# Attention sums divided where they lie, rows' places counted on GpSimd, and a new order of the last batches

**Profile.** The page is one execution under the profiler, slowest core; times in us unless marked ns, Lnnn a source line. Parts: engine busy times, 40 slices in busy tenths (PEclk is TensorE's granted clock), DMA queues, the critical chain, the costliest instruction groups (busy, mean ns, idle before and its releaser), DMA issues.

```text
span 459.9 us, 9231 instructions
## 1 busy us (share of the span) xinstructions
PE 323.8 (70%) x2149; PEld 287.5 (63%) x2149; DVE 309.9 (67%) x1257; ACT 244.4 (53%) x869; POOL 170.2 (37%) x243
## 2 busy tenths in 40 slices
PE   0811998969596979779850320499999999999600
PEld 0710776758485757557640220499999999999600
DVE  0698926879686979796878668256666666666344
ACT  1353603474748282846483410278787878888600
POOL 4000000000000361718167766046676767666700
PEclk9985899999888888998875555599999999999955
DMA  4999996999997999986531112222222222222189
GB/s 100 383 420 422 391 358 205 382 427 421 384 386 314 376 364 356 388 305 224 190 93 47 46 46 77 58 54 67 74 69 69 69 69 69 69 69 70 41 256 297
DMA packets 40641, 97.82 MB, mean 213 GB/s; under 512 B 5922, under 2 KB 28704, under 8 KB 32160
## 3 DMA queue, kind: packets, MB, share of 16 engines
q1 hardware_dynamic: 36112, 87.94, 52.6%
q0 software_dynamic: 4496, 9.52, 5.9%
HBM read 85.29 MB, written 12.14 MB: 212 GB/s over the span
## 4 chain that ended last, share of the span: by engine, by line
PE 52%; DVE 17%; ACT 12%; issue 5%; DMA 5%; SPq 4%; POOL 3%; POOLq 0%; DVEq 0%; ACTq 0%
PE ps L651 15%; PE ps L660 14%; PE ps L539 14%; DVE mask L952 4%; PE ps L551 4%; POOL disp L475 3%; DMA x<-in_x_rows 3%; SPq L416 2%; ACT ta L772 2%; PE ps L642 2%; PE ps L566 2%; ACT te L789 1%; ACT L794 1%; ACT L786 1%; ACT vec L792 1%
## 5 line engine op out<-in xcount | busy, mean ns | idle before, releaser
L539 PE MATMUL ps<-mask,g 128*128 128x512 f32 x448 | 121.5, 429 | 26.8 <-DVE mask L952 26.8
L539 PEld LDWEIGHTS ps<-mask,g 128*128 128x128 f32 x448 | 91.0, 208 | 50.6 <-DVE mask L952 31.1
L460 POOL TENSOR_TENSOR still<-nhalf 128x1 f32<-128x1 f32 x80 | 20.8, 260 | 234.3 <-DVE slot L1298 188.8
L874 ACT ACTIVATE hT<-ps,b1c 128x128 f32<-128x128 f32 x288 | 82.1, 376 | 2.8 <-PE ps L651 2.8
L952 DVE TENSOR_SCALAR mask<-raw 128x2048 fp32r<-128x2048 int32 x64 | 77.0, 1220 | 4.0 <-PE ps L539 2.6
L651 PE MATMUL ps<-xsT,w1c 128*128 128x128 f32 x576 | 79.0, 282 | 0.0
L483 POOL DMA_INDIRECT planes<-ys,yid x72 | 74.0, 1028 | 12.0 <-issue 10.1
L660 PE MATMUL ps<-w2c,hT 128*128 128x128 f32 x576 | 75.8, 275 | 0.0
L475 POOL DMA_INDIRECT disp<-xrow,slot x64 | 69.0, 1077 | 18.3 <-issue 17.5
L651 PEld LDWEIGHTS ps<-xsT,w1c 128*128 128x128 f32 x576 | 72.5, 198 | 0.1
L660 PEld LDWEIGHTS ps<-w2c,hT 128*128 128x128 f32 x576 | 70.1, 192 | 0.0
(11 more groups left out here) (223 smaller groups left out, 463.7 us busy)
## 6 DMA issues: line engine op xcount, KB each, us to landing
raw<-in_adjT SPq DMA_DIRECT2D x64, 1024.0 KB, 8.4
xs<-disp SPq DMA_DIRECT2D x72, 65.0 KB, 1.9
w<-in_w SPq DMA_DIRECT2D x2, 2048.0 KB, 8.5
yplane<-planes SPq DMA_DIRECT2D x16, 256.0 KB, 4.5
x<-in_x_rows SPq DMA_DIRECT2D x4, 512.0 KB, 9.6
xT<-in_xT SPq DMA_DIRECT2D x4, 512.0 KB, 10.0
out<-x SPq DMA_DIRECT2D x8, 256.0 KB, 4.1
planes<-ys,yid POOLq DMA_INDIRECT x72
```

The costliest lines, as they stand in the source:

```text
L539: m = mmul(ps[par][:], g[:, k, HALF * h + a, :], edges[:, a], start=(h == 0 and a == 0 and k == 0), stop=(h == 1 and a == HALF - 1 and k = ...
L874: m = act.activation(hT[:, j % 4, k * P:(k + 1) * P], ps[j % 4][:, k * P:(k + 1) * P], ACT.Gelu, bias=b1c[:, j % 4, k:k + 1])
```

**Old kernel.**

| what | us |
|---|---|
| median of 3 runs (lowest to highest) | 460.04 (459.62 to 460.25) |
| the profiled execution's own time / its span | 461.7 / 459.9 |
| PE / DVE / ACT / POOL busy in the span | 323.8 / 309.9 / 244.4 / 170.2 |
| DVE `mask` (L952), 64 instructions: busy, mean of one | 77.0, 1.220 |
| indirect DMAs into `disp` (L475), 64: busy, mean of one | 69.0, 1.077 |
| chain of waits: idle of GpSimd ahead of the last batch's indirect DMAs | 4.16 |
| loads of the planes at the end: 16 of 256 KB, median from issue to landing | 4.5 |
| stretch from 435 to 460 us (planes in, sum, out): length, mean DMA rate | 25, 257 GB/s |

**Task.**

```python
x = x + gnn(layernorm(x), adj)        # block 1
x = x + ffn(layernorm(x))             # block 2

# gnn: h = features of each row;  e = h @ a1 + (h @ a2).T
att = softmax(where(adj > 0, e, -9e15), axis=1)   # a row without a neighbour: plain mean of h
emb = proj(elu(att @ h))
out = expmap0(sigmoid(logmap0(emb)))

# ffn: 8 experts, each row goes to its two best
top_w, top_i = top_k(x @ Wg + bg, 2);  top_w = softmax(top_w)
out = sum over the two: top_w * (gelu(x @ W1[e] + b1[e]) @ W2[e] + b2[e])
```

**Modification.**

- The sums stay in PSUM: VectorE takes only the reciprocals of the weights there, and ScalarE scales from PSUM. The copy out of PSUM is gone, and so is the predicated copy for rows without neighbours: ScalarE forms `alone` (1 where the weight is 0) and TensorE adds `alone` x `hsum` into the same PSUM region.
- The four-instruction computation of the rows' places moves from VectorE to GpSimd, which issues the indirect DMAs; VectorE only copies the prefix counts out of PSUM.
- The 32-step sum of `x` on TensorE (`sum_x`) is issued before TensorE waits for `g`, not between the two halves of the first batch.
- ScalarE's LayerNorm root (`deviation`) comes directly behind the eviction; VectorE's `norm_scale` comes between masks 4 and 5, and mask 7 comes ahead of `elu`.
- After the last batch the steps are in another order.
- Rows are numbered so in the planes that a partition's rows lie together: a load of a plane reads 4 rows (2 KB) in a run instead of one (512 bytes).

```diff
-                    src = planes[k * N + c * FCH * P:k * N + (c + 1) * FCH * P, :].rearrange("(t p) d -> p t d", p=P)
+                    src = planes[k * N:(k + 1) * N, :].rearrange("(p t) d -> p t d", t=NT)[:, FCH * c:FCH * c + FCH, :]
...
-            st.did(pool.iota(ia[:, 0:NT], pattern=[[P, NT]], base=0, channel_multiplier=1))
+            st.did(pool.iota(ia[:, 0:NT], pattern=[[1, NT]], base=0, channel_multiplier=NT))
...
+            def place(b):          # GpSimd
+                st, par = Steps(pool, s_plc, PL * b), b % XR
+                pool.wait_ge(s_pre, b + 1)
+                st.did(TTp(out=rowid[:], in0=prefix[:, 0:GB * E].rearrange("p (k e) -> p k e", e=E),
+                           in1=run[:].unsqueeze(1).to_broadcast([P, GB, E]), op=ALU.add))
+                st.settle()
+                TTp(out=run[:], in0=run[:], in1=prefix[:, GB * E:GB * E + E], op=ALU.add).then_inc(s_run, 1)
+                st.step(TTp(out=pick[:].rearrange("p (c k) e -> p c (k e)", c=TOP), in0=onehot[:].rearrange("p c k e -> p c (k e)"),
+                           in1=rowid[:].rearrange("p k e -> p (k e)").unsqueeze(1).to_broadcast([P, TOP, GB * E]), op=ALU.mult))
+                for w in (4, 2):
+                    st.step(TTp(out=pick[:, :, 0:w], in0=pick[:, :, 0:w], in1=pick[:, :, w:2 * w], op=ALU.add))
+                st.step(TTp(out=slotf[:], in0=pick[:, :, 0], in1=pick[:, :, 1], op=ALU.add))
...
+                pool.tensor_copy(slot[:, par], slotf[:]).then_inc(s_sl, 1)
...
             for b in range(NB):
                 if b == NB - 3:
                     padding_rows()
+                place(b)
                 pool.wait_ge(s_sl, b + 1)
+                pool.wait_ge(s_gwt, b + 1)
...
+            pe.wait_ge(s_al, 1)    # TensorE, ahead of the wait for s_flag
+            for t in range(NT):
+                m = mmul(ps[5][0:1, 0:D], vec[:, 15, t:t + 1], x[:, t, :], start=(t == 0), stop=(t == NT - 1))
+            m.then_inc(s_u, 1)
...
             def rows_of_sums(b, par):
                 pe.wait_ge(s_ev, b + 1)
-                if not (isinstance(b, int) and b < 1):
-                    pe.wait_ge(s_pf, b)
+                pe.wait_ge(s_ub, 3)
+                pe.wait_ge(s_e2, b)
                 for k in range(GB):
-                    m = mmul(ps[2 + k // 2][:, k % 2 * G:k % 2 * G + G], oT[:, par, k * P:(k + 1) * P], wpost[:],
-                             start=True, stop=True)
+                    sums = ps[2 + k // 2][:, k % 2 * G:k % 2 * G + G]
+                    mmul(sums, oT[:, par, k * P:(k + 1) * P], wpost[:], start=True, stop=False)
+                    m = mmul(sums, alone[0:1, k * P:(k + 1) * P], hsum[0:1, :], start=False, stop=True)
                 m.then_inc(s_po, 1)
...
             def evict(b, par):
                 act.wait_ge(s_at, 2 * b + 2)
+                act.activation(alone[0:1, :], ps[par][0:1, :], ACT.Relu, scale=-ALONE, bias=ones[0:1, 0:1])
                 act.activation(oT[:, par, :], ps[par][:], ACT.Copy).then_inc(s_ev, 1)
...
-                    st.did(act.activation(ta[:, k, :], tk[:, k, 0:D], ACT.Copy, scale=bv[:, 28, k:k + 1]))
+                    st.did(act.activation(ta[:, k, :], ps[2 + k // 2][:, k % 2 * G:k % 2 * G + D], ACT.Copy, scale=bv[:, 28, k:k + 1]))
...
             def batch(c):          # ScalarE
                 evict(c, c % 2)
+                if c >= 2:
+                    deviation(c - 2)
                 if c >= 1:
                     sigmoid(c - 1)
...
                 elu_exp(c)
-                if c >= 2:
-                    deviation(c - 2)
...
-            def take(b):
...
+            def divide(b):         # VectorE
                 v.wait_ge(s_po, b + 1)
-                v.tensor_copy(tk[:, 0:2, :].rearrange("p k g -> p (k g)"), ps[2][:, 0:2 * G]).then_inc(s_tk, 1)
-                v.tensor_copy(tk[:, 2:4, :].rearrange("p k g -> p (k g)"), ps[3][:, 0:2 * G]).then_inc(s_pf, 1)
...
+                v.wait_ge(s_e2, b)
+                for i in range(2):
+                    v.reciprocal(bv[:, 28, 2 * i:2 * i + 2],
+                                 ps[2 + i][:, 0:2 * G].rearrange("p (k g) -> p k g", g=G)[:, :, D]).then_inc(s_e1, 1)
...
+            def copy_prefix(b):
                 v.wait_ge(s_pr, b + 1)
...
+                v.tensor_copy(prefix[:], ps[6][:, 0:(GB + 1) * E]).then_inc(s_pre, 1)
...
                 make_mask(b, 4)    # VectorE, batch(b), c = b - 1
+                if c >= 2:
+                    norm_scale(c - 2)
                 make_mask(b, 5)
-                take(c)
-                divide(c, elu_steps(c))
+                divide(c)
                 make_mask(b, 6)
                 if c >= 1:
                     exp_bound(c - 1)
-                if c >= 2:
-                    norm_scale(c - 2)
+                make_mask(b, 7)
                 elu(c)
                 if c >= 1:
                     exp_root(c - 1, est)
-                make_mask(b, 7)
...
             choice1(o, och)        # VectorE, behind the last batch
             choice2(o, och)
+            gate_weights(o, och)
+            copy_prefix(o)
             norm_scale(n)
...
-            gate_weights(o, och)
-            place(o)
             choice1(n, nch)
...
+            log_roots(l, lst)
+            log_scale(l)
             residual(m, mst)
-            log_roots(l, lst)
             variance(m)
-            log_scale(l)
+            exp_bound(l)
             norm_scale(m)
             rows_by_dve(m)
+            exp_root(l, est)
             copy_by_dve(m)
-            exp_bound(l)
+            residual(l, est)
             choice1(m, mch)
-            exp_root(l, est)
             choice2(m, mch)
             gate_weights(m, mch)
-            place(m)
-            residual(l, est)
+            copy_prefix(m)
             variance(l)
```

More of the change, by code:

```diff
@@ L33 @@
 LN_EPS = 1e-5
+ALONE = 1e30
 THETA_MIN = float(np.float32(1.0 + 1e-7))
@@ L131, in gnn_moe_kernel @@
         cmpb = at("cmpb", [P, SLOTS, E], F32, MASK + 62656)[:]
+        tabs = at("tabs", [P, 2, SLOTS], F32, MASK + 64960)
         spare = at("spare", [P, SPARE, ROW], F32, SCR)[:]
@@ L164, in gnn_moe_kernel @@
         sqj = sb("sqj", [P, 4, D], BF16)
-        tk = sb("tk", [P, GB, G])
-        alone = sb("alone", [P, GB, 1], U32)
+        tk = sb("tk", [P, 2, G])
+        alone = sb("alone", [1, QW])
         ta = sb("ta", [P, GB, D])
@@ L186, in gnn_moe_kernel @@
         both = sb("both", [P, GB * E], BF16)
+        prefix = sb("prefix", [P, (GB + 1) * E])
         run = sb("run", [P, E])
@@ L195, in gnn_moe_kernel @@
         padrow = sb("padrow", [P, E], I32)
-        tabs = sb("tabs", [P, 3, SLOTS])
         tabi = sb("tabi", [P, 2, SLOTS], I32)
@@ L257, in gnn_moe_kernel @@
         s_po = sem("sums_turned")
-        s_pf = sem("attention_taken")
-        s_tk = sem("take_dve_steps")
         s_e1 = sem("elu_operand")
@@ L285, in gnn_moe_kernel @@
         s_pr = sem("prefix_ready")
+        s_pre = sem("prefix_copied")
         s_sl = sem("rows_addressed")
+        s_run = sem("running_counts")
         s_sp = sem("dispatch_begun")
@@ L291, in gnn_moe_kernel @@
         s_pd = sem("padding_rows_out")
-        s_ea = sem("elu_dve_steps")
         s_eb = sem("log_dve_steps")
@@ L297, in gnn_moe_kernel @@
         s_ch = sem("choice_dve_steps")
-        s_plc = sem("place_dve_steps")
+        s_plc = sem("place_pool_steps")
+        s_gwt = sem("gate_weights_ready")
+        s_rp = sem("onehot_read")
         s_tab = sem("tables_ready")
@@ L465, in padding_rows @@
                 pool.tensor_copy(pad[:, :, D + 1], padid[:]).then_inc(s_padz, 1)
+            TTp, PL = pool.tensor_tensor, 5
+            def place(b):
[10 more added lines that the diff above has]
+                st.step(TTp(out=slotf[:], in0=pick[:, :, 0], in1=pick[:, :, 1], op=ALU.add))
+                assert st.n == PL
+                if b >= XR:
+                    pool.wait_ge(s_sc[par], 16 * TOP * GB * (b // XR))
+                pool.tensor_copy(slot[:, par], slotf[:]).then_inc(s_sl, 1)
             for b in range(NB):
@@ L620, in _ @@
             attend_first(0)
-            sum_x()
+            spread_u()
             attend_first(1)
-            spread_u()
             sum_h()
@@ L768, in elu_exp @@
                 st, par = Steps(act, s_bas, BAS * b), b % 2
-                act.wait_ge(s_e1, b + 1)
+                act.wait_ge(s_e1, 2 * b + 2)
                 for k in range(GB):
-                    st.did(act.activation(ta[:, k, :], tk[:, k, 0:D], ACT.Copy, scale=bv[:, 28, k:k + 1]))
+                    st.did(act.activation(ta[:, k, :], ps[2 + k // 2][:, k % 2 * G:k % 2 * G + D], ACT.Copy, scale=bv[:, 28, k:k + 1]))
                 st.settle()
@@ L848, in _ @@
             deviation(n)
+            gate_exp(o)
             sigmoid(m)
-            gate_exp(o)
             elu_exp(l)
@@ L857, in _ @@
             log_theta(l)
+            sigmoid(l)
             deviation(m)
-            sigmoid(l)
```

(52 more changed lines are left out.)

**Outcome.** Change in run time: -1.7%.

The changed kernel takes 452.8 us (median of 4 runs, 452.36 to 453.07) against 460.14 us before (459.62 to 461.9): a ratio of 0.9833, 95% interval 0.9805 to 0.986, or 7.3 us less.

The account below looks back on a forecast made before the run. The prediction took a loop through three engines to set the attention's batch period, with DMA the next bound. Savings of 11.5 (loop), 4 (sum of x), 1 (dispatch) and 2 us (end) sum to 18.5 us: 441.5 us, range 432 to 452.

Parts of the forecast that it names:

- I count 1 us saved: Behind the attention: VectorE's last places come earlier, GpSimd spends about 2 us a batch on places; net 1 us saved.
- a serial bound over the last batches: Dispatch behind the attention: about 2 us of places a batch between GpSimd's dispatches bind it over the last five batches.
- each instruction would take 1.10 us: Strongest way to slower: seven GpSimd instructions lengthen each of the last five batches by 7.7 us, 480 us; slower 0.05.
- the loop of the batches: Attention: cutting the loop through three engines lowers the period from 23.2 to 21.3 us; six batches save 11.5 us.
- 4 us for the sum of x: First batch: its 7.08 us leave the chain but run some 3 us past TensorE's wait for g; 4 us remain.
- mask 7 ahead of elu: Attention: mask 7 then waits only for the sigmoid's squares, not ScalarE's sigmoid and ELU, which cuts the three-engine loop.
- the next bound: Attention after the loop is cut: DMA engines, busy 0.93 at 349 GB/s, bind next; new period put at 21.3 us.
- the longer runs: End of the kernel: the planes' longer runs should take 2 us off the 25 us there.

**Why the prediction was wrong.**

The way was right and the size was not: 441.5 us was forecast (432 to 452), 452.8 us measured. The main cause of the measured outcome is a gain made early, and a second gain of which one engine took back more than half. The sum of x, moved to where TensorE waits anyway, gives 5.9 us of the 7.3 us: alone in the kernel before, it brought 459.92 to 454.03 us (by the interval of the ratio, 4.2 to 7.2 us less). All other edits together add little to the time, though they let the attention end some 9 us earlier still, since computing the rows' places on GpSimd makes that engine the serial bound behind the attention. With the places of the last four batches back on VectorE and all else as changed, the kernel took 445.9 us instead of 452.8. In the traces this puts the last transfer 2.7 us earlier (3.6 us in the dispatch, less 0.9 us by which the attention ended later) and shortens the expert stage, which the edit does not touch, by 2.6 us; so not all of the 6.9 us is shown to come from the places.

- **The step that failed: "I count 1 us saved" behind the attention.** The attention ended 14.5 us earlier by the two traces, the last transfer of the dispatch only 9.5 us: 5.0 us lost where 1 us saved was forecast, the largest part of the miss. The mechanism stood in the prediction, that GpSimd would be a serial bound over the last batches with about 2 us of places in each, and 2 us was the right size (1.97 us). It was not carried through the sum. Before, GpSimd idled 1.58, 1.06 and 4.19 us ahead of three of the last four batches; after, it waits for no other engine from 214.11 to 278.96 us, with 2.6 us between the last transfer of a batch and the first of the next. That VectorE hands over its last counts at 259.79 us no longer helps, since GpSimd gets to them at 266.23 us. Two runs confirm it from both sides. From the end of the attention to the last transfer 56.7 us passed before and 61.7 us after, and 58.1 us with the last four places on VectorE. With the product and sums of a place done twice in the last four batches, the stretch from batch 3's dispatch to the last transfer was 67.2 us instead of 61.8 us, and the time 456.56 us.

- **A place takes twice as long on GpSimd.** From the first to the last instruction of one, 1.97 us on GpSimd (214.11 to 216.08 us), 0.97 us on VectorE before (155.73 to 156.70 us). Seven instructions stand there in place of five, since three sums replace one reduction; like for like, they take 0.19 to 0.32 us against 0.16 to 0.22 us, 1.1 to 1.5 times as long. The Trainium skill, GPSIMD Engine Reference, section 3.1 "Elementwise", gives a factor of 1.96 for a sum of 2048 columns; these instructions of 8 to 64 columns show a smaller one. The prediction feared that each instruction would take 1.10 us, as one does beside a mask. During the attention two of a place's seven do (1.15 and 1.21 us at 146.55 and 148.98 us); in the last five batches each takes 0.19 to 0.47 us.

- **The attention: right in sum.** Forecast 11.5 us for the loop of the batches and 4 us for the sum of x, 15.5 us; measured 9.5 and 5.0 us, 14.5 us. The sum of x was sized well: it takes 8.89 us in its new place and ends 3.9 us behind the old start of the first batch, but the first half of that batch then takes 7.52 us instead of 9.82 us. TensorE, which now works on the sum from 40.6 us on, was granted 1.00 of its clock from 46 to 56 us (its level of 2.4 GHz) instead of a mean of 0.78.

- **The reason for the loop's gain was only partly right, and its sum came near by luck.** The prediction put the gain on mask 7 ahead of elu, spread it evenly as 1.9 us over each of six batches, and set the next bound on the DMA engines at 21.3 us a batch, a figure that no row gave. From eviction to eviction the batches took 18.8, 20.9, 23.6, 24.4, 24.2, 22.3 and 26.6 us before and 18.1, 19.5, 18.6, 24.9, 23.3, 23.4 and 23.5 us after. So three early batches gave 7.0 us, the next three lost 0.7 us and the last one gave 3.1 us. Later the DMA engines were busy all the time (0.98 to 0.99 at 377 to 378 GB/s from 146.6 to 193.3 us), but in the trace no mask waits for a transfer there; the loads wait for masks to free their buffers, and the chain of waits runs through ScalarE and VectorE. With the old order within a batch restored and the rest as changed, the kernel took 453.76 us, 1.0 us more and within the noise; of the 13.9 us by which the last batch is evicted earlier, 3.7 us go with the order, 5.6 us come with the sum of x alone, and 4.6 us are left for the other edits, the work taken off VectorE among them, if the parts simply add up. TensorE's granted clock rose too, from 0.83 to 0.94 in stretches of 20 us between 90 and 210 us to 0.91 to 1.00; whether that is a cause of the gain or follows from it was not tested.

- **A second theory fell:** that the early LayerNorm root closes a new loop through ScalarE. With the root back behind the ELU the kernel took 454.64 us, no less, and the chain of waits then ran through TensorE's turning of the sums instead. In the later batches at least two ways of almost equal length meet, and cutting one shows the other.

- **The end and the expert stage.** 2 us were forecast for the longer runs; alone they gave 1.2 us (459.02 us, with no change just inside the interval). The loads were issued over 3.1 us less, but the 512-byte stores, which were not changed, over 1.4 us more. The Trainium skill, DMA: Bandwidth & Descriptors, section "Why small descriptors are slow (HBM only)", tells of a fixed overhead per packet; the trace agrees in that the loads gain where the packets from 430 us to the end fall from some 12,800 to 6,700. The expert stage was taken as unchanged and took 1.4 us more (150.4 to 151.8 us from the last transfer of the dispatch to the planes).

**What to carry to other kernels.**

When work moves to an engine that looks idle on the average, add it up in the stretch where that engine's other work stands in a queue. During the attention GpSimd waited 5.6 us and more ahead of a place, so the place was free; behind the attention 1.3 us more a batch lengthened the dispatch by the full 5.4 us. Look first for work that can fill a wait in the start: here the sum of x delayed the first batch by 3.9 us, took 7.1 us off the chain behind it, and kept TensorE at work so that the first half of the batch ran 2.3 us faster. Read a gain stage by stage in the traces, since a gain of 14.5 us and a loss of 5 us look like a small change in the time.

**What was not expected of the hardware.**

Rank-one matmuls are not small here. The turning of the sums took 1.05 us for its 8 instructions; with the `alone` matmuls between them 16 instructions take 3.3 us. TensorE's timelines (start, length, instruction), before:

```profile
159.85 1.05 PE L560 MATMUL ps<-wpost,oT 128*128 128x129 f32 x8
```

and after:

```profile
172.94 0.38 PE L590 MATMUL ps<-wpost,oT 128*128 128x129 f32 x2
173.25 0.48 PE L591 MATMUL ps<-hsum,alone 1*128 1x129 f32 x2
...
175.75 0.48 PE L591 MATMUL ps<-hsum,alone 1*128 1x129 f32 x2
```

The granted clock was 0.84 in the stretch around the first and 1.00 around the second, so the clock is not the reason; which part of it the alternation of the two kinds has was not tried.

The expert stage does not take the same time in kernels that have the same code for it. From the last transfer of the dispatch to the first load of the planes it took 149.1 us (the sum of x alone), 149.2 us (the last four places on VectorE), 150.4 us (before), 150.4 us (the old order), 150.5 us (the numbering alone), 150.7 us (the places twice), 151.8 us (after) and 151.8 us (the root back), in one traced execution of each. Two places account for most of it.

The first is the start. The first groups of layer 1 take 1.71 us each while TensorE is granted 0.50 of its clock, its level of 1.2 GHz, and 0.89 us at 1.00; they come behind a stretch in which TensorE stood waiting for the first dispatched rows (23.5 us after, 16.2 us before). The second group, in the chains of waits (start, length, what) after, and with the last four places on VectorE:

```profile
286.66 1.71 PE ps L675 x8
```

```profile
283.92 1.24 PE ps L677 x8
```

The first three groups together take 5.1 us before and after, 3.9 us with the sum of x alone and 4.0 us with the last four places on VectorE, where the clock rose about one group sooner.

The second is the turn of the loop of 8 slots. Its first group of layer 1 before:

```profile
319.65 0.90 PE ps L651 x8
...
334.84 0.95 PE ps L651 x8
```

and after, where the second group is longer too:

```profile
323.65 1.13 PE ps L675 x8
...
325.78 0.97 PE ps L675 x8
...
339.13 1.03 PE ps L675 x8
```

Over all turns this makes about 1.5 us after, 0.4 us before and 0.3 us with the last four places on VectorE. So of the 2.6 us by which the expert stage was shorter in that run, 1.1 us lie at the start and 1.2 us in the turns. Why the clock rose sooner, and why the turns differ, stays open, and so does whether other executions of the same kernels would show the same. The differences are as large as several of the effects measured here, so those were read from the traces and not from the times alone.
